# A feed-forward, state-space and feed-forward block on one core: the scan's first tile, the step-size products of the projection and the first loads in another order

## The diff under test

In the front, the first quarter of the indices is loaded in one piece per half of the partitions instead of two, and the separate first masks of 512 columns are gone. The first 512 KB of x are loaded behind all four quarters. The layer norm statistics of group 0 stand behind the masks of the third quarter, and the normalization stands behind two masks of the fourth; TensorE's transposes of it keep their place, ahead of the fourth quarter's products. In the projection, the dt products stand two chunks later in TensorE's list; ScalarE's splits move with them, and the copies into `dt_tok` go from ScalarE to the end of VectorE's list. In the scan, the row exponentials are taken in step 1, in two halves, each behind a part of tile 1's decays; VectorE writes tile 0's block diagonal; in tile 0 there is no product with the zero state, no sum with it, and the new state is a copy.

```diff
             sp.dma_start(T["vec"][:, :], A["vec"]).then_inc(vec_in, 16)
-            sp.dma_start(gu_idx[0:H64, 0, 0:GN], A["gu"][:, 0, 0:GN]).then_inc(gu_first, 16)
-            sp.dma_start(gu_idx[0:H64, 0, GN:], A["gu"][:, 0, GN:]).then_inc(gu_in[0], 16)
-            sp.dma_start(gu_idx[0:H64, 1, :], A["gu"][:, 1, :]).then_inc(gu_in[1], 16)
-            sp.dma_start(T["x_res"][:, 0:GT, :], x_in_dram[:, 0:GT, :]).then_inc(x0_in, 16)
-            for q in range(2, QTR):
+            sp.dma_start(gu_idx[0:H64, 0, :], A["gu"][:, 0, :]).then_inc(gu_in[0], 16)
+            for q in range(1, QTR):
                 sp.dma_start(gu_idx[0:H64, q, :], A["gu"][:, q, :]).then_inc(gu_in[q], 16)
+            sp.dma_start(T["x_res"][:, 0:GT, :], x_in_dram[:, 0:GT, :]).then_inc(x0_in, 16)
             sp.dma_start(dn_idx[0:H64, 0:HALVES, :], A["dn"]).then_inc(dn_in, 16)
...
         def _(dve):
-            def masks(unit):
-                for p in range(1, PAIRS):
+            def masks(unit, first=1, end=PAIRS):
+                for p in range(first, end):
                     n = unit * (PAIRS - 1) + p - 1
...
                         src = dn_idx[:, 2 * d:2 * d + halves, :].rearrange("p a c -> p (a c)")
-                    if unit == 0 and p < FIRST:
-                        dst, src = dst[:, GN:], src[:, GN:]
                     dve.tensor_scalar(dst, src, entry[:, p:p + 1], None, ALU.is_equal).then_inc(mask_ok, 1)
...
             norm.dve_start(dve)
-            dve.wait_ge(gu_first, 32)
-            for p in range(1, FIRST):
-                dve.tensor_scalar(mask_d[p - 1][:, 0:GN], gu_idx[:, 0, 0:GN], entry[:, p:p + 1], None, ALU.is_equal
-                                  ).then_inc(mask_first, 1)
-            for unit in range(QTR):
+            for unit in range(QTR - 1):
                 dve.wait_ge(gu_in[unit], 32)
                 masks(unit)
-                if unit == 1:
-                    dve.wait_ge(x0_in, 16)
-                    norm.dve_stats(dve, 0)
-                if unit == 2:
-                    norm.dve_xn(dve, 0)
+            dve.wait_ge(x0_in, 16)
+            norm.dve_stats(dve, 0)
+            dve.wait_ge(gu_in[QTR - 1], 32)
+            masks(QTR - 1, 1, 3)
+            norm.dve_xn(dve, 0)
+            masks(QTR - 1, 3)
             norm.dve_lo(dve, 0)
...
         def _(act):
-            act.dma_start(gu_idx[H64:P, 0, 0:GN], A["gu"][:, 0, 0:GN]).then_inc(gu_first, 16)
-            act.dma_start(gu_idx[H64:P, 0, GN:], A["gu"][:, 0, GN:]).then_inc(gu_in[0], 16)
-            for q in range(1, QTR):
+            for q in range(QTR):
                 act.dma_start(gu_idx[H64:P, q, :], A["gu"][:, q, :]).then_inc(gu_in[q], 16)
...
                         dve.scalar_tensor_tensor(raw, raw, 0.0, ln[:, :], ALU.max, ALU.add).then_inc(dt_ok, 1)
-                    if not ahead and n == 2:
+                    if not ahead and n == 3:
                         dve.wait_ge(hi_ok, GROUPS)
...
                                               ALU.subtract).then_inc(rest_ok, 1)
-                    if not ahead and n == 3:
+                    if not ahead and n == 4:
                         dve.wait_ge(hi_ok, GROUPS + 1)
...
                         norm.dve_lo(dve, g + 1)
+            dve.wait_ge(tr_dt, 3)
+            for q in range(GROUPS):
+                dve.tensor_copy(by_token(dt_tok, q), quarter(pt_dt, q)).then_inc(dttok_ok, 1)
...
                     pool.tensor_copy(pre[:, x, 0:HALO], pre[:, x, GN:GN + HALO]).then_inc(carry_ok, 1)
-            pool.wait_ge(tr_dt, 2)
+            pool.wait_ge(tr_dt, 3)
             pool.memset(T["w"][:, :, :], 0.0).then_inc(T["blank"], 1)
...
                     silu(B4, 1)
-                    act.wait_ge(tr_dt, 1)
+                if (g, c) == (B4, 1):
                     for q in range(GROUPS):
+                        act.wait_ge(tr_dt, q // 2 + 1)
                         act.activation(by_token(ab[:, 0, :, :], q), quarter(pt_a, q), ACT.Copy).then_inc(hi_ok, 1)
-                if (g, c) == (B4, 0):
                     silu(B4, 2)
+                if (g, c) == (LAST, CONV_C[3]):
+                    silu(B4, 3)
                     act.wait_ge(rest_ok, GROUPS)
                     act.activation(part(1), rest[:, :], ACT.Copy).then_inc(hi_ok, 1)
-                if (g, c) == (LAST, CONV_C[4]):
+                if (g, c) == (B4, 2):
                     act.wait_ge(rest_ok, GROUPS + 1)
                     act.activation(part(2), rest[:, :], ACT.Copy).then_inc(hi_ok, 1)
-                    for q in range(GROUPS):
-                        act.activation(by_token(dt_tok, q), quarter(pt_dt, q), ACT.Copy).then_inc(dttok_ok, 1)
-                if (g, c) == (B4, 2):
-                    silu(B4, 3)
                 if (g, c) == (B4, 3):
...
                     norm.pe_transpose(pe, g + 1)
-                if (g, c) == (LAST, CONV_C[2]):
+                if (g, c) == (B4, 1):
                     pe.wait_ge(norm.lo_ok, 2 * GROUPS * KC + KC)
...
                                         start=True, stop=True)
-                    ins.then_inc(tr_dt, 1)
+                        if t % GT == GT - 1:
+                            ins.then_inc(tr_dt, 1)
                     for t in range(GROUPS * HT):
...
                         decays_of_rows(0)
-                if do_b:
-                    wait(pe, "dl_ok", 4)
+                if do_b and b_:
                     wait(pe, "xdt_ok", min(a, TILES - 1) + 1)
-                    wait(pe, "state_ok", b_ + 1)
+                    wait(pe, "state_ok", b_)
                     for b in range(NB):
...
                     ins.then_inc(s["from_ok"], 1)
+                if do_b:
+                    if b_ == 0:
+                        wait(pe, "dl_ok", 2)
                     wait(pe, "w_ok", NB * (b_ + 1) if b_ < LAST else NB * LAST + NB - 1)
...
                 if do_b:
+                    if b_ == 0:
+                        wait(pe, "dl_ok", 4)
                     wait(pe, "m_ok", (UNITS - 1) * (b_ + 1))
...
                     wait(act, "w_ok", NB * (a - 1))
-                    wait(act, "tmp_ok", a - 1)
+                    wait(act, "tmp_ok", a - 2)
                     act.activation(ends[a % 2][:, :].rearrange("p (n h) -> p n h", h=HEADS), seg[u_ % 2][:, 0:NB + 1, :],
...
+            def exps_of_rows(kind):
+                wait(act, "row_ok", 2)
+                for n in range(2 * kind, 2 * kind + 2):
+                    act.activation(dl[:, kind, n % 2 * 2:n % 2 * 2 + 2, :, :].rearrange("p b t h -> p b (t h)"),
+                                   row_bank[n], ACT.Exp).then_inc(s["dl_ok"], 1)
+
             for x in range(4):
...
                     decays(a, 0)
+                    if a == 1:
+                        exps_of_rows(0)
                     decays(a, 1)
                     decays(a, 2)
+                    if a == 1:
+                        exps_of_rows(1)
+                        act.wait_ge(T["blank"], 2)
+                        wait(act, "set_ok", 2)
                 if z == LAST:
...
                     decays(a, 4)
-                if a == 0:
-                    for n in (2, 3, 0, 1):
-                        wait(act, "row_ok", 1 if n > 1 else 2)
-                        act.activation(dl[:, n // 2, n % 2 * 2:n % 2 * 2 + 2, :, :].rearrange("p b t h -> p b (t h)"),
-                                       row_bank[n], ACT.Exp).then_inc(s["dl_ok"], 1)
-                    act.wait_ge(T["blank"], 2)
-                    wait(act, "set_ok", 2)
-                    blocks_of_x(0)
                 if b_ == LAST:
...
-            dve.memset(state[0][:, :], 0.0).then_inc(s["state_ok"], 1)
             norm.dve_start(dve)
...
                                       ).then_inc(s["xdt_ok"], 1)
+                if a == 0:
+                    wait(dve, "set_ok", 2)
+                    wait(dve, "xdt_ok", 1)
+                    for b in range(NB):
+                        r = slice(Q * b, Q * b + Q)
+                        dve.tensor_copy(xbd[0][r, :, b, :], heads(xdt[0][r, :])).then_inc(s["xbd_ok"], 1)
                 if do_z:
...
                     masked(a, 2)
-                if do_b:
+                blocks = lambda ap: ap.rearrange("p (b h d) -> p b h d", b=NB, d=PD)
+                if b_ == 0:
+                    dve.memset(y[:, 0:P], 0.0).then_inc(s["t2_ok"], 1)
+                    wait(dve, "dl_ok", 2)
+                    wait(dve, "prior_ok", 1)
+                    dve.tensor_tensor(blocks(y[:, :])[:, 1:, :, :], blocks(prior[:, :])[:, 1:, :, :],
+                                      dl[:, 0, 1:, 0, :].unsqueeze(3).broadcast_to([P, NB - 1, HG, PD]), ALU.mult
+                                      ).then_inc(s["y1_ok"], 1)
+                    wait(dve, "new_ok", 1)
+                    dve.tensor_copy(state[1][:, :], new[:, :]).then_inc(s["state_ok"], 1)
+                if do_b and b_:
                     wait(dve, "dl_ok", 4)
-                    wait(dve, "from_ok", b_ + 1)
```

(33 more changed lines are left out.)

## The computation

```python
def ghost_linear(x, idx, lut):                      # weights are looked up in a table of 16 values
    return jnp.einsum('bsh,oh->bso', x, lut[idx])

def ffn(x, lut, gate_idx, up_idx, down_idx):        # HIDDEN 256, INTER 688
    h = silu(ghost_linear(x, gate_idx, lut)) * ghost_linear(x, up_idx, lut)
    return ghost_linear(h, down_idx, lut)

def attn(hidden, in_proj_w, conv_w, conv_b, A_log, D, dt_bias, norm_w, out_proj_w):
    proj = hidden @ in_proj_w * mup                 # [1, 2048, 256] @ [256, 1344]
    z, xBC, dt = split(proj)                        # 512, 768, 64 heads
    xBC = silu(causal_conv4(xBC) + conv_b)          # x 64 heads of 8, B 128, C 128
    dt = softplus(dt + dt_bias)
    dA = exp(dt * -exp(A_log))
    def step(state, inp):                           # state starts at zero
        state = state * dA_t + outer(dt_t * x_t, B_t)
        return state, C_t . state
    y = scan(step, zeros, ...) + D * x
    yn = y * rsqrt(mean(y * y) + EPS) * norm_w
    return (yn * silu(z)) @ out_proj_w

x = x + 0.5 * ffn(layernorm(x), ...)                # x is [1, 2048, 256] float32
x = x + attn(layernorm(x), ...)
x = x + 0.5 * ffn(layernorm(x), ...)
```

## The kernel as it stood

| what | value |
|---|---|
| median of 3 runs | 519.86 us (518.34 to 520.81) |
| the profiled execution's own time, its span | 518.19 us, 516.5 us |
| busy in the span: TensorE, VectorE, ScalarE, GpSimd | 473.5, 374.7, 284.0, 160.9 us |
| mean granted clock of TensorE | 0.98 of full speed |
| front up to the last mask of the gate and up weights | 0 to 34.7 us |
| one mask of 1,408 columns on VectorE in the quarters (6.13 us for seven) | 0.88 us |
| last chunk of the projection on TensorE, last work of ScalarE | ends at 227.3 us, 228.46 us |
| scan starts; its third step (a = 2) starts on TensorE | 228.7 us, 250.7 us |
| one chunk of the projection on TensorE at full clock (68 products in 15.45 us, six a chunk) | 1.36 us |
| ScalarE's four copies into `dt_tok` | 0.66 + 0.68 us |
| one later step of the scan | about 10.1 us |

### Its profile

How to read it: one execution, slowest core, us unless ns; L and a number is a source line. 1 busy time by engine, 2 the same in 40 slices (tenths; PEclk the granted TensorE clock), 3 DMA queues, 4 the chain that set the end, 5 groups by cost and what they waited for, 6 DMA issues and landing times.

```text
span 516.5 us, 17146 instructions
## 1 busy us (share of the span) xinstructions
PE 473.5 (92%) x7486; PEld 396.9 (77%) x7486; DVE 374.7 (73%) x742; ACT 284.0 (55%) x513; POOL 160.9 (31%) x216
## 2 busy tenths in 40 slices
PE   4899999999989995986899999999978999999997
PEld 3557797988878884875688878887867778898987
DVE  7998936466769999844788888788859866556543
ACT  3658535253328999798556665567635423323241
POOL 1100040203042111114667676676746411000000
PEclk9999999999989999797999999999989999999999
DMA  8960080000000000100000000000350000101001
GB/s 206 207 241 1 1 339 7 0 3 1 0 1 0 3 0 0 42 22 3 4 6 4 5 4 6 4 5 4 134 220 4 4 2 0 42 7 35 22 21 42
DMA packets 7387, 21.31 MB, mean 41 GB/s; under 512 B 784, under 2 KB 5392, under 8 KB 6672
## 3 DMA queue, kind: packets, MB, share of 16 engines
q1 hardware_dynamic: 6832, 18.05, 10.7%
q10 hardware_dynamic: 480, 2.16, 1.8%
HBM read 12.87 MB, written 6.55 MB: 38 GB/s over the span
## 4 chain that ended last, share of the span: by engine, by line
PE 32%; issue 9%; POOL 8%; ACT 4%; DVE 3%; POOLq 0%; DVEq 0%; ACTq 0%
POOL w L1264 6%; PE intra L898 4%; PE seg L876 2%; PE yo L1016 2%; POOL tmp L1281 1%; PE XB L987 1%; PE new L999 1%; PE XB L68 1%; PE BG L68 1%; PE yo L70 1%; PE yo L68 1%; PE yo L69 1%; PE new L68 1%; PE XB L950 1%; PE new L70 1%
## 5 line engine op out<-in xcount | busy, mean ns | idle before, releaser
L1264 POOL TENSOR_TENSOR w<-xdt,ends 32x512 f32<-32x512 f32 (+3 forms) x63 | 66.5, 1074 | 4.2 <-PE prior L994 2.8
L657 DVE SCALAR_TENSOR_TENSOR cv<-pre,vec,cv 128x512 f32<-128x512 f32 x72 | 52.9, 750 | 5.5 <-ACT cv L695 3.8
L1043 ACT ACTIVATE seg<-seg 128x512 f32<-128x512 f32 x64 | 35.8, 578 | 32.6 <-PE seg L876 32.5
L1131 DVE TENSOR_TENSOR mmat<-seg,gs 128x512 f32<-128x512 f32 x64 | 42.5, 684 | 11.3 <-ACT seg L1043 11.3
L528 POOL TENSOR_TENSOR n_rstd<-n_ve,m_half 128x4 f32<-128x4 f32 x12 | 13.1, 1088 | 120.2 <-DVE n_ve L523 120.1
L876 PEld LDWEIGHTS seg<-abk,m_seg 96*32 96x32 bf16 x2048 | 20.7, 97 | 24.1 <-DVE mmat L1131 12.7
L68 PE MATMUL pj<-n_xT,win 128*128 128x512 f32 x88 | 35.6, 405 | 2.3 <-PEq L130 2.3
L1056 ACT ACTIVATE f_hT<-f_h 128x512 fp32r<-128x512 f32 (+1 forms) x24 | 15.2, 632 | 40.1 <-DVE f_h L1142 40.1
L69 PE MATMUL pj<-n_xT,win 128*128 128x512 f32 x88 | 35.0, 397 | 0.0
L876 PE MATMUL seg<-abk,m_seg 96*32 96x64 bf16 x2048 | 27.2, 196 | 8.4 <-ACT ends L1047 4.7
L70 PE MATMUL pj<-n_xT,win 128*128 128x512 f32 x88 | 34.8, 395 | 0.0
(11 more groups left out here) (264 smaller groups left out, 1454.9 us busy)
## 6 DMA issues: line engine op xcount, KB each, us to landing
wgu_dram<-wgu SPq DMA_DIRECT2D x1, 2816.0 KB, 8.2
wgu<-wgu_dram SPq DMA_DIRECT2D x1, 2816.0 KB, 10.5
out<-x_res SPq DMA_DIRECT2D x8, 256.0 KB, 2.1
x_res<-in_x SPq DMA_DIRECT2D x1, 1536.0 KB, 23.6
wd_dram<-wd SPq DMA_DIRECT2D x1, 1536.0 KB, 11.6
wd<-wd_dram SPq DMA_DIRECT2D x1, 1536.0 KB, 13.8
win_raw<-in_in_w SPq DMA_DIRECT2D x1, 1408.0 KB, 26.4
gu_idx<-in_gu ACTq DMA_DIRECT2D x3, 352.0 KB, 9.1
```

The lines of the kernel that those rows point to most:

```text
L657: dve.scalar_tensor_tensor(dst, pre[:, x, k:k + GN].rearrange("p (t c) -> p t c", c=P), cw[:, x, k:k + 1], dst, ALU.mult, ALU.add).then_in ...
L1043: act.activation(seg[u_ % 2][:, :, :], seg[u_ % 2][:, :, :], ACT.Exp).then_inc(s["exp_ok"], 1)
L1131: dve.tensor_tensor(mmat[a % 2][:, i, :], seg[u_ % 2][:, :, :], gs[a % 2][:, i].unsqueeze(2).broadcast_to([P, IU, HEADS]), ALU.mult).then_ ...
L1264: pool.tensor_tensor(heads(w[r, n, :]), heads(xdt[a % 2][r, :]), ends[a % 2][r, n * HEADS:(n + 1) * HEADS].unsqueeze(2) .broadcast_to([Q * ...
```

## On the chip

The edit saved 1.3% of the run time.

The change made the kernel faster: 511.98 us (511.37 to 514.06, 4 runs) against 519.17 us (518.34 to 520.81, 4 runs) of the kernel before on the same chip, a ratio of 0.987 with a 95% interval of 0.984 to 0.990. The profiled execution took 512.58 us, its span 510.7 us against 516.5 before.

What follows compares the result with a forecast made beforehand. Each place touched was taken to be paced by one engine: VectorE in the front, ScalarE in the changed projection, ScalarE then TensorE at the scan's start. Sum: 519.9 - 6.2 - 2.2 + 0.5 = 512.0 us, range 509.0 to 515.5.

Steps and rivals of the forecast that it cites:

- The scan's start: Start of the scan: third step about 6.2 us sooner, from about 4.5 us less ScalarE work and 1.9 us less product.
- The projection: Projection: two chunks fill TensorE's 6.08 us wait for dt; TensorE could gain some 5 us, but 2.2 us is counted.
- ScalarE being the bound: Projection: ScalarE, busy 13.96 of the 15.45 us behind the dt wait, becomes the bound, limiting the gain to 2.2 us.
- The four copies of dt: Projection: ScalarE loses 1.3 us of dt copies and empties the banks sooner, within the 2.2 us gain.
- The front: Front, paced by VectorE: about even, but TensorE idles about 4 us ahead of the fourth quarter; 0.5 us charged.
- even balance: Front: VectorE's same masks, minus the 1.00 us wait for x, minus the cost of the split that bought an early start.
- cold clock: Front: about 4 us of TensorE idle time could halve its clock and make the fourth quarter late by 1.3 us.
- The steady steps: Later steps of the scan: should keep their pace and carry the gain to the end; no time change counted.

## Afterwards

### Why the prediction held as a total, and where its steps missed

The main cause of the gain is the scan's start. ScalarE no longer does the row exponentials of all tiles (1.97 us) and tile 0's block diagonal (2.56 us) ahead of tile 1's decays, and TensorE no longer waits 3.9 us for them and then runs the product with the zero state at half clock (1.90 us). With this part of the change alone the kernel took 510.53 us against 515.77 us, a ratio of 0.9879 (0.9832 to 0.9926), and the stretch from tile 0's to tile 2's xdt (the product of dt and x) went from 22.60 to 15.86 us. The second cause is the projection: with its part alone the kernel took 512.50 us against 515.77 us, a ratio of 0.9935. The front's part alone took 519.15 us, a ratio of 1.0047 and a loss. The product of the three ratios, 0.9879 x 0.9935 x 1.0047 = 0.986, is close to the whole change's 0.987 and 0.984 in its two measurements; by the medians the three parts make 0.990.

- **The scan's start was forecast to save 6.2 us.** It saved 6.7 us (22.60 to 15.87). The mechanism was right: TensorE's wait went from 3.89 to 0.23 us, and the product with the zero state, which had held it for 1.7 us, is gone. These two are 5.4 us (3.66 and 1.69). The sum had no term for two other things that the traces show: the products of w (xdt weighted by the decays) that follow had run at half clock too (1.50 and 1.86 us, now 0.86 and 1.13), and a wait of 1.29 us that nothing in the profile explains shrank to 0.35. That the size came so close is in part luck. The lines of the kernel before:

```profile
243.53 1.50 PE L994 MATMUL prior<-w,bg 128*32 128x128 f32 x24
244.95 1.86 PE L999 MATMUL new<-w,bg 128*128 128x512 f32 x2
...
250.44 0.32 PE L876 MATMUL seg<-abk,m_seg 96*32 96x64 bf16 x18 [1.29 <-issue]
```

- **The projection was forecast to save 2.2 us, ScalarE being the bound.** It saved 3.7 us (29.62 to 25.91 us from the first step-size operation to the scan's first tile). All five profiled executions that had this part took 25.90 to 25.92 us for it, the three without it 28.40 to 29.71. TensorE did lose its 6.08 us wait, and ScalarE and VectorE became the engines in front: 9.96 and 9.75 us busy of the 10 us around the dt products, against which TensorE was busy 8.13. The term that was sized too small is ScalarE's idle time. The four copies of dt that it gives up were counted as 1.3 us, and its busy time from the first step-size operation to its end of the projection fell by 1.4 us, from 24.79 to 23.35. That left some 0.9 us for banks emptied sooner, but its idle time fell by 2.3 us, from 3.85 to 1.59, and 1.5 of what is left are waits for VectorE. In the two lines (length, then busy time of TensorE, its weight loads, VectorE, ScalarE, GpSimd), first before, then after:

```profile
199.82:228.46 28.64, 21.41 (x94) 18.01 (x92) 22.45 (x31) 24.79 (x44) 2.09 (x3) 0.88 0.12 28
```

```profile
201.34:226.28 24.94, 21.00 (x94) 16.49 (x92) 23.52 (x36) 23.35 (x40) 2.62 (x3) 0.93 0.13 32
```

One reason can be that I had added up ScalarE's list from the durations of its rows, while its operations start closer than they last (a copy of 0.60 us at 199.90 us in the kernel before is followed by the next operation at 200.39); that was not tested. The clock did not recover: in all five executions TensorE waited 1.85 to 1.87 us for a bank shortly before the dt products and ran a part of them at half clock.
- **The front was charged 0.5 us, an even balance plus a part of a possible 1.3 us from a cold clock.** It lost 2.9 us up to the down weights in the first profile, and 2.1 to 2.9 us with its part alone against the two other profiles on that chip. The mechanism had been named, and the term for it was sized too small: TensorE idled 3.68 us ahead of the transposes, and behind it the clock was at half, 1.2 GHz. It came in each of the three profiled executions with that idle time (mean clock from 30 to 36 us 0.50, 0.72 and 0.72). The half clock lasted 5.7 us in the first profile, from 30.2 to 35.9 us, and some 3.4 us in the other two. With 16 products of no use filling the same idle time the clock stayed at 1.00 and the down weights started at 37.40 us instead of 39.09, 1.7 us sooner. The kernel took 507.68 us against 509.14 us of the changed kernel beside it, in four runs each that overlap. The even balance was nearly so: VectorE was through with its share of the front at 34.5, 35.3 and 35.9 us in the three executions of the old front and at 35.5 to 35.8 us in four of the new, the one whose filling ran too long aside. The wait of 1.00 us for x that the change was to save stands in only one of those three.
- **The steady steps were forecast to keep their pace.** In the first profile they lost 3.4 us (142.68 to 146.08 us for 13 steps). The step held all the same: the identical kernel took 142.69 us for them in a second profile, perhaps on another chip, and the changed scan alone 141.90. What varied were mainly TensorE's waits on nothing that the profile shows, 7.7 against 5.4 us.
- **Misses cancelled, and one gain had not been seen.** The saving was forecast as 7.9 us and measured as 7.2. In the first profile the scan's start and the projection gave 2.0 us more than forecast and the front took 2.4 us more. The front's loss is partly given back where the projection starts: TensorE idles 2.2 to 2.3 us there in all eight profiled executions of the two kernels and their variants, and in three of them, the changed kernel's two among them, the clock stayed full behind it. Those need 161.1 to 161.2 us between the down weights and the step sizes, the other five 162.5 to 162.6. The steady steps took 3.4 us back in that one profile. So the total of 512.0 us was met by luck as well as by the mechanism, from terms that were off by 0.5 to 2.4 us.

The page "TensorE: Matmul & The Clock Gate" of the Trainium skill says under "What's actually happening" that the engine's clock is halved by default and activity releases it, with 1.2 and 2.4 GHz as the only two levels. The rows agree: granted clocks of 0.50 and 1.00, and products of 512 columns that take 0.39 us at one and 0.63 at the other.

The longest wait between TensorE's own instructions is 2.5 to 3.3 us in every profile (3.29 in both of the changed kernel, 2.91 before), while the weights of the last block are loaded. The page "Runtime: NRT & Kernel Launch" of the Trainium skill says under "Instruction fetch mechanics" that a long kernel is streamed in blocks of 16 KiB, at a cost that is mostly hidden. The packets agree, 16 KB each on the instruction queue of the changed kernel (queue: packets, MB, share):

```profile
q8 instruction: 58, 0.95, 0.8%
```

One of them was moved within the wait of 3.29 us, beside the weights. If that wait is for it, not all of the cost is hidden when DMA is busy. That was not tested. Around two of the short waits of the steady steps, 0.63 and 0.70 us, no DMA packet moved at all, so the cause of the short ones stays open.

### What to carry to other kernels

When an operation is pushed behind others on one engine, look at which engine stands in order behind its result. Here VectorE's normalization ended 5.2 us behind the third quarter's masks instead of 1.3, and TensorE's transposes, which nobody moved, turned that into an idle time of 3.7 us and a half clock for up to 5.7 us more; either move the consumer too, or price the gap with the clock. Measure each part of a combined change alone: this one was a gain of 5 to 6 us, a gain of some 3 us and a loss of 2 to 3 us under one total.

Do not read a difference of 3 us in a long steady stretch from one profile of each kernel; a second profile of the same code, perhaps on another chip, differed by as much.

### What the runs showed of the hardware that was not expected

An idle time of TensorE of nearly equal length can halve its clock or not. At the projection's start, with 2.23 or 2.31 us of idle time, three executions went on at full clock and five did not, and the stretch behind it takes 1.3 us longer when it does not. The two waits of one length, first of the kernel before, then of the second profile of the changed kernel:

```profile
150.81 0.69 PE L68 MATMUL pj<-n_xT,win 128*128 128x512 f32 x1 [2.31 <-PEq L130]
```

```profile
152.70 0.47 PE L68 MATMUL pj<-n_xT,win 128*128 128x512 f32 x1 [2.31 <-PEq L130]
```

And the stretches around them, first before, then the changed kernel's second profile (the clock is the third number from the end):

```profile
152.00:155.00 3.00, 3.00 (x10) 2.32 (x10) 0.98 (x7) 1.27 (x2) 1.76 (x2) 0.62 0.02 5
```

```profile
152.00:156.00 4.00, 3.30 (x17) 2.75 (x18) 2.44 (x12) 1.51 (x3) 1.23 (x2) 1.00 0.01 4
```

A shorter wait did it every time elsewhere: behind 1.85 to 1.87 us, with another 0.55 us of idle time some 3 us ahead of it, the clock fell to half in all five executions with the changed projection, within 2 us of the wait's end.

The length of a half-clock stretch varied as well: 5.1 us behind the 6.08 us wait for dt in the kernel before, and 3.1 us behind the same 6.08 us wait with the front's part alone, which is why that kernel reached the scan 1.2 us sooner (28.40 us instead of 29.62).
